# A folded query weight, squares on ScalarE and norm rows on GpSimd in a two-layer block

## The diff under test

The first three products of `attention1` become two. Before, normalized rows were transposed, multiplied by the query weight, biased and scaled, and multiplied by the keys. Now the raw rows of `x` are transposed and multiplied by `keys_in`, which holds the centring of the norm, the query weight, the scale and the keys; the norm's inverse and the bias's share (`key_bias`) come in by one operation of VectorE for each batch. Three products and three copies by ScalarE make these tables once, in the places of `keep_warm` matmuls or beside them. For the second group the subtraction of the maximum is the bias of the tanh, and three of the elementwise steps go from VectorE to ScalarE. The norm rows of the first layer's experts (group 1) and of `experts1` (both groups) go from VectorE to GpSimd. In the loop the steps of group 1 stand one to three chunks earlier, and the two reciprocals stand a chunk apart.

```diff
+  def pool_rows(self, nc, pool, g, out):
+    pool.wait_ge(self.steps.sem, self.steps.upto(g))
+    for t in range(self.n):
+      nc.gpsimd.tensor_scalar(out[:, t, :], self.tile(g, t), self.mean(g, t), self.inverse(g, t),
                   ALU.subtract, ALU.mult).then_inc(self.rows.sem, 1)

...
 W3_STEPS = CH // 2
-W3_LOOPS = (7, 8, 9, 13, 13, 14, 15, 16, 17, 18, 20, 21)
+W3_LOOPS = (11, 11, 12, 13, 14, 15, 16, 17, 18, 19, 20, 21)
...
           pool.wait_ge(small_ready.sem, 4)
-          pool.wait_ge(a_norm.rows.sem, a_norm.rows.upto(g))
+          pool.wait_ge(a_norm.turned.sem, a_norm.turned.upto(g))
+          pool.wait_ge(a_norm.steps.sem, a_norm.steps.upto(g))
...
+        nc.gpsimd.memset(half_one[:, 1:2], -1.0).then_inc(tables_zeroed.sem, 1)
+        pool.wait_ge(const_in.sem, 32)
+        nc.gpsimd.tensor_scalar(centre[:, :], ident, 1.0, -1.0 / D, ALU.mult, ALU.add)\
+          .then_inc(tables_zeroed.sem, 1)
         pool.wait_ge(tables_zeroed.sem, 1)
...
         f_norm.pool_inverse(nc, pool, 1, exponent)
-        pool.wait_ge(f_norm.rows.sem, f_norm.rows.upto(1))
+        f_norm.pool_rows(nc, pool, 1, f_xn[:, 1, :, :])
...
         b_norm.pool_inverse(nc, pool, 0, exponent)
-        pool.wait_ge(b_norm.rows.sem, b_norm.rows.upto(0))
+        after_attention0(pool)
...
         piece_low_(small + 7)
-        for i in range(5):
+        for i in range(W3_FIRST):
           w3_low_(i)
         b_norm.pool_inverse(nc, pool, 1, exponent)
-        for i in range(5, W3_STEPS):
+        pool.wait_ge(b_norm.turned.sem, 1)
+        b_norm.pool_rows(nc, pool, 1, b_xn[:, :, :])
+        for i in range(W3_FIRST, W3_STEPS):
           w3_low_(i)
         for n in SPLIT:
...
         def a_turned_rows(g):
           if g:
-            act.wait_ge(q1_made.sem, g)
+            act.wait_ge(s_made.sem, g)
           a_norm.scalar_full(nc, act, g, bank_p, a_xt[:, :])

-        def a_queries(g):
-          act.wait_ge(q1_made.sem, g + 1)
-          if g == 0:
-            act.wait_ge(small_ready.sem, 4)
-          if g:
-            act.wait_ge(s_made.sem, g)
-          nc.scalar.activation(qt[:, :], bank_p[:, 0:GT], ACT.Identity, bias=bqs[:, :], scale=D ** -0.5)\
-            .then_inc(q1_ready.sem, 1)
+        def fold_weight():
+          act.wait_ge(fold_made.sem, 1)
+          nc.scalar.mul(wc[:, :], bank_c[:, 0:D], TANH_SCALE * D ** -0.5).then_inc(fold_ready.sem, 1)
+
+        def fold_keys():
+          act.wait_ge(fold_made.sem, 2)
+          nc.scalar.copy(keys_in[:, :], bank_z[0][:, 0:AS]).then_inc(fold_ready.sem, 1)
+
+        def fold_bias():
+          act.wait_ge(fold_made.sem, 3)
+          nc.scalar.copy(key_bias[:, :], bank_z[1][:, 0:AS]).then_inc(fold_ready.sem, 1)

...
-            nc.scalar.activation(ex1[:, :, :], ss1[:, :, :], ACT.Tanh, scale=TANH_SCALE)\
-              .then_inc(ex1_tanh.sem, 1)
+            for t in range(NB):
+              nc.scalar.activation(ex1[:, t, :], ss1[:, t, :], ACT.Tanh, bias=top[:, t:t + 1])\
+                .then_inc(ex1_tanh.sem, 1)
+            act.wait_ge(ex1_tanh.sem, NB)
+            act.wait_ge(tables_zeroed.sem, 6)
+            nc.scalar.activation(ss1[:, :, :], ex1[:, :, :], ACT.Identity, bias=half_one[:, 0:1],
+                      scale=-0.5).then_inc(ex1_steps.sem, 1)
           else:
-            nc.scalar.activation(ex1[:, :, :], ss1[:, :, :], ACT.Exp).then_inc(ex1_ready.sem, 1)
+            nc.scalar.activation(ex1[:, :, :], ss1[:, :, :], ACT.Exp, scale=1 / TANH_SCALE)\
+              .then_inc(ex1_ready.sem, 1)
+
+        def a_unfold():
+          act.wait_ge(ex1_steps.sem, 1 + NB)
+          nc.scalar.activation(ex1[:, :, :], ss1[:, :, :], ACT.Square, bias=half_one[:, 1:2])\
+            .then_inc(ex1_steps.sem, 1)
+          act.wait_ge(ex1_steps.sem, 2 + NB)
+          nc.scalar.activation(ex1[:, :, :], ex1[:, :, :], ACT.Square).then_inc(ex1_steps.sem, 1)

         def a_turned(g):
...
-            nc.scalar.mul(bqs[:, :], lcol("bq"), D ** -0.5).then_inc(small_ready.sem, 1)
+            nc.scalar.mul(bqs[:, :], lcol("bq"), TANH_SCALE * D ** -0.5).then_inc(small_ready.sem, 1)
...
         tail_high(0)
         front_turned(1)
+        fold_keys()
         tail_tanh(0)
         front_tanh(1)
+        fold_bias()
...
...
         router0.scalar_exp(nc, act, 1)
         after_attention0(act)
         a_turned_rows(0)
-        a_queries(0)
...
-          if n == 11:
+          if n == 9:
             a_exps(1)
...
-          if n == 8:
+          if n == 6:
             a_turned_rows(1)
-          if n == 9:
-            a_queries(1)
-          if n == 13:
+          if n == 11:
+            a_unfold()
+          if n == 12:
             a_turned(1)
-          if n == 19:
+          if n == 17:
             b_high(1)
...

-        def a_rows(g):
-          if g:
-            dve.wait_ge(a_norm.turned.sem, g)
-          a_norm.vector_rows(nc, dve, g, a_xn[:, :, :])
-
         def a_shift(g):
-          scores = bank_p[:, 0:NB * S].rearrange("t (b s) -> t b s", b=NB)
           dve.wait_ge(s_made.sem, g + 1)
-          nc.vector.tensor_reduce(top[:, :], scores, AX.X, ALU.max).then_inc(s_top.sem, 1)
-          dve.wait_ge(s_top.sem, g + 1)
+          dve.wait_ge(a_norm.steps.sem, a_norm.steps.upto(g))
+          dve.wait_ge(fold_ready.sem, 3)
           if g:
             dve.wait_ge(ex1_ready.sem, g)
-          nc.vector.tensor_tensor(ss1[:, :, :], scores,
-                      top.rearrange("t (b o) -> t b o", o=1).to_broadcast([T, NB, S]),
-                      ALU.subtract).then_inc(ss1_ready.sem, 1)
-
-
-        def a_halve():
-          dve.wait_ge(ex1_tanh.sem, 1)
-          nc.vector.tensor_scalar(ss1[:, :, :], ex1[:, :, :], -0.5, 0.5, ALU.mult, ALU.add)\
-            .then_inc(ex1_steps.sem, 1)
+          for t in range(NB):
+            b = g * NB + t
+            nc.vector.scalar_tensor_tensor(out=ss1[:, t, :], in0=bank_p[:, t * S:(t + 1) * S],
+                           scalar=a_norm.inverse(g, t), in1=key_bias[:, b * S:(b + 1) * S],
+                           op0=ALU.mult, op1=ALU.add).then_inc(s_steps.sem, 1)
+          dve.wait_ge(s_steps.sem, s_steps.upto(g, NB))
+          if g:
+            nc.vector.tensor_reduce(top[:, :], ss1[:, :, :], AX.X, ALU.max, negate=True)\
+              .then_inc(ss1_ready.sem, 1)
+          else:
+            nc.vector.tensor_reduce(top[:, :], ss1[:, :, :], AX.X, ALU.max).then_inc(s_steps.sem, 1)
+            dve.wait_ge(s_steps.sem, s_steps.upto(g))
+            nc.vector.tensor_tensor(ss1[:, :, :], ss1[:, :, :],
+                        top.rearrange("t (b o) -> t b o", o=1).to_broadcast([T, NB, S]),
+                        ALU.subtract).then_inc(ss1_ready.sem, 1)

         def a_invert(t):
           dve.wait_ge(ex1_steps.sem, 1)
           nc.vector.reciprocal(ss1[:, t, :], ss1[:, t, :]).then_inc(ex1_steps.sem, 1)

-        def a_unfold():
-          dve.wait_ge(ex1_steps.sem, 1 + NB)
-          nc.vector.tensor_scalar(ex1[:, :, :], ss1[:, :, :], -1.0, None, ALU.add).then_inc(ex1_steps.sem, 1)
-          for k in range(2):
-            dve.wait_ge(ex1_steps.sem, 1 + NB + k + 1)
-            nc.vector.tensor_tensor(ex1[:, :, :], ex1[:, :, :], ex1[:, :, :], ALU.mult)\
-              .then_inc(ex1_steps.sem, 1)
-
         def a_totals(g):
           if g:
-            dve.wait_ge(ex1_steps.sem, 6)
...
           gated0(e)
-          if e == 4:
-            front_rows(1)
...
         after_attention0(dve)
-        a_rows(0)
...
         gated0(E0 + 3)
-        b_rows(0)
...
           for k in range(len(SUMS)):
             if sum_end(k) - 1 in due(n - 1, DOWN_LAG):
               add_sum(k)
-          if n == 12:
-            a_invert(1)
-
...
             a_norm_(1)
-          if n == 7:
-            a_rows(1)
+          if n == 8:
+            a_shift(1)
+          if n == 9:
+            a_invert(0)
           if n == 10:
-            a_shift(1)
-          if n == 11:
-            a_halve()
-            a_invert(0)
+            a_invert(1)
           if n == 12:
-            a_unfold()
+            a_totals(1)
           if n == 13:
-            a_totals(1)
+            a_residual(1)
           if n == 14:
-            a_residual(1)
-          if n == 15:
             b_norm_(1)
           if n == 18:
-            b_rows(1)
-          if n == 20:
             b_low(1)
-          if n == 21:
+          if n == 19:
             b_logits(1)
           for k in router_steps[1:]:
...
             pe.wait_ge(r_ready.sem, n - 1)
+          if n == E0:
+            pe.wait_ge(fold_ready.sem, 3)
...

         def a_turn(g):
           pe.wait_ge(dn_ready.sem, dn_ready.upto(g))
-          a_norm.tensor_turn(nc, pe, g, bank_p, a_xn, ident)
-
-        def a_queries(g):
+          pe.wait_ge(f_done.sem, f_done.upto(g))
+          for t in range(NB):
+            last = nc.tensor.transpose(bank_p[:, t * D:(t + 1) * D], x[:, g * NB + t, :], ident)
+          last.then_inc(a_norm.turned.sem, 1)
+
+        def a_scores(g):
```

(98 more changed lines are left out.)

## What the kernel has to compute

```python
x = x + tanh(g_xattn[0]) * attention0(layernorm(x), ctx)   # 16 heads
x = x + tanh(g_ffn[0])   * experts0(layernorm(x))          # 8 experts, top 2
x = x + tanh(g_xattn[1]) * attention1(layernorm(x), ctx)   # one head, below
x = x + tanh(g_ffn[1])   * experts1(layernorm(x))          # SwiGLU, 8 experts, top 4, and a shared one
# attention1, D = 128, 128 queries and 77 keys a batch:
qp = q @ Wq.T + bq;  kp = k @ Wk.T + bk;  vp = v @ Wv.T + bv
out = softmax(qp @ kp.T / sqrt(D)) @ vp
```

## Baseline

| | before |
|---|---|
| time, median of 3 | 136.58 us (136.5 to 136.79) |
| profiled execution, its own time | 136.4 us |
| its span on the slowest core | 133.6 us |
| TensorE matmuls busy | 123.5 us (92%) |
| VectorE busy | 104.1 us (78%) |
| ScalarE busy | 82.7 us (62%) |
| GpSimd busy | 72.1 us (54%) |
| TensorE's share of the chain that ended last | 77% |
| VectorE's and ScalarE's share of it | 12% and 6% |
| mean granted clock | 0.996 to 1.0 on the eight cores |

### Profiler output for the unedited kernel

The page is one execution under the profiler, slowest core; times in us unless marked ns, Lnnn a source line. Parts: engine busy times, 40 slices in busy tenths (PEclk is TensorE's granted clock), DMA queues, the critical chain, the costliest instruction groups (busy, mean ns, idle before and its releaser), DMA issues.

```text
span 133.6 us, 3251 instructions; the slowest of 8 cores (133.0 to 133.6 us)
## 1 busy us (share of the span) xinstructions
PE 123.5 (92%) x1049; PEld 98.5 (74%) x1049; DVE 104.1 (78%) x355; ACT 82.7 (62%) x205; POOL 72.1 (54%) x90
## 2 busy tenths in 40 slices
PE   6986999999899899988999999988999999999992
PEld 2364787787677476654667898978998899999981
DVE  1488999999899863496787799699889968877572
ACT  3043599998857795665865656646654386667730
POOL 8505677989434669922470062913563156566730
PEclk9999999999999999999999999999999999999998
DMA  3657899100008089500000000000000010000001
GB/s 117 161 123 201 240 327 346 66 0 2 5 0 234 2 237 255 138 2 0 5 0 0 0 0 0 5 5 0 0 5 0 0 39 5 2 5 0 0 2 39
DMA packets 5074, 8.57 MB, mean 64 GB/s; under 512 B 671, under 2 KB 2848, under 8 KB 5058
## 3 DMA queue, kind: packets, MB, share of 16 engines
q1 hardware_dynamic: 4834, 8.16, 20.8%
q0 software_dynamic: 80, 0.14, 0.8%
q10 hardware_dynamic: 144, 0.07, 0.2%
HBM read 8.25 MB, written 0.26 MB: 64 GB/s over the span
## 4 chain that ended last, share of the span: by engine, by line
PE 77%; DVE 12%; ACT 6%; issue 3%; DVEq 0%; ACTq 0%
PE bank L1737 13%; PE bank L308 7%; PE bank L309 7%; PE bank L307 7%; PE bank L1419 6%; PE bank L1582 5%; PE bank L1430 4%; PE bank L1441 4%; PE bank L1565 2%; ACT a_p L740 2%; PE bank L1492 2%; ACT a_p L737 1%; PE bank L141 1%; PE bank L1708 1%; PE bank L1553 1%
## 5 line engine op out<-in xcount | busy, mean ns | idle before, releaser
L849 ACT ACTIVATE si<-bank 128x256 f32<-128x256 f32 x48 | 18.5, 385 | 15.0 <-PE bank L309 13.8
L1190 DVE TENSOR_TENSOR gated<-bank,si 128x256 f32<-128x256 f32 x48 | 20.1, 418 | 6.6 <-ACT si L849 6.4
L640 POOL TENSOR_TENSOR agl<-gated,agh 128x256 f16<-128x256 f32 x22 | 14.7, 669 | 12.1 <-ACT agh L859 11.8
L625 POOL TENSOR_TENSOR a_p<-a_p 77x512 f16<-77x512 f32 x13 | 14.8, 1154 | 2.3 <-ACT a_p L740 2.0
L1737 PE MATMUL bank<-l_w,gated 128*128 128x128 f32 x104 | 15.8, 276 | 0.1
L1737 PEld LDWEIGHTS bank<-l_w,gated 128*128 128x128 f32 x104 | 13.6, 191 | 0.6 <-DVE x L1216 0.3
L1419 PE MATMUL bank<-idle 128*128 128x512 bf16 x37 | 12.8, 461 | 1.2 <-DVE idle L1253 1.2
L308 PE MATMUL bank<-xl,w2h 128*128 128x256 f16 x48 | 13.1, 273 | 0.0
L308 PE MATMUL bank<-xl,w1h 128*128 128x256 f16 x48 | 13.1, 272 | 0.0
L309 PE MATMUL bank<-xh,w1h 128*128 128x256 f16 x48 | 13.1, 272 | 0.0
L307 PE MATMUL bank<-xh,w1l 128*128 128x256 f16 x48 | 13.1, 272 | 0.0
(11 more groups left out here) (230 smaller groups left out, 342.7 us busy)
## 6 DMA issues: line engine op xcount, KB each, us to landing
ring<-in_w SPq DMA_DIRECT2D x8, 384.0 KB, 8.2
l_w<-in_w SPq DMA_DIRECT2D x4, 384.0 KB, 7.0
wf<-in_wf SPq DMA_DIRECT2D x1, 526.5 KB, 4.9
ring<-in_ws SPq DMA_DIRECT2D x2, 256.0 KB, 7.5
we<-in_ws SPq DMA_DIRECT2D x1, 512.0 KB, 8.5
a_wa<-in_wa SPq DMA_DIRECT2D x3, 128.0 KB, 4.1
wl<-in_wl SPq DMA_DIRECT2D x1, 265.0 KB, 5.5
x<-in_x SPq DMA_DIRECT2D x1, 256.0 KB, 3.3
```

Source lines behind the costliest of these rows:

```text
L625: nc.gpsimd.tensor_tensor(p2[:, u % 4, :], p32[:, u % 2, :], p1[:, u % 4, :], ALU.subtract)\
L640: nc.gpsimd.tensor_tensor(agl[:, n % HALVES, :], ag[:, n % SLOTS, :], agh[:, n % HALVES, :], ALU.subtract).then_inc(ag_low.sem, 1)
L849: nc.scalar.activation(si[:, n % 2, :], bank_h1[n % 2][:, 0:GT], ACT.Silu).then_inc(si_ready.sem, 1)
L1190: nc.vector.tensor_tensor(out, bank_h2[n % 2][:, 0:GT], si[:, n % 2, :], ALU.mult)\
```

## Measured

Slower: a run takes 0.62% more time than it did.

| | before | changed |
|---|---|---|
| time, median (6 runs each) | 136.45 us | 137.31 us (137.05 to 137.62) |
| ratio to before, 95% interval | | 1.0062 (1.0042 to 1.0082) |
| span of the profiled execution, slowest core | 133.6 us | 134.4 us |

The account below looks back on a forecast made before the run. TensorE was taken to bound the loop, a chain of small steps over TensorE, ScalarE and VectorE the first layer's expert stages. 1.3 us less 0.15 plus 0.15 gave 1.3 us saved: 135.3 us, range 134.5 to 136.3.

Parts of the forecast that it names:

- the removed query product: In the chunk loop: group 1's query product, which held TensorE from 84.40 to 84.83, goes, saving about 0.43 us.
- the 0.87 us wait: At chunk 12: the exponentials' transposes no longer wait for VectorE's last squaring, saving 0.87 us.
- the transposes of x at chunk 6: Right behind chunk 6: the turn waits for rows of x written until 80.62, a new wait of about 0.15 us.
- the fold's products: Before the loop: 308-column products, some 0.7 us each, with ScalarE's copy delay what follows by most of a microsecond.
- also hands norm rows to GpSimd: Before the loop: VectorE gives norm rows to GpSimd, a reason for perhaps 0.2 us gained in a stage counted as even.
- a gain of 0.15 us: Stage before the loop: counted as even, perhaps 0.2 us gained, and entered in the sum as 0.15 us.
- The way to the other side: Fold costs the stage 1 us; ScalarE and VectorE waits hold up chunks' Silu and product: 136.9 us; chance of slower 0.09.
- the 1.15: In the loop: 1.3 us from the removed query product and the ended squaring wait, less the new 0.15 us wait.

## Afterwards

### Why the prediction was wrong

The main cause of the slowdown is the part of the change that moves the norm rows ahead of `experts1` from VectorE to GpSimd. With both groups' rows put back on VectorE and all the rest of the change kept, the kernel took 135.54 us, 0.71% (95% interval 0.45 to 0.97%) under the kernel before; with them on GpSimd it is 0.62% over. In all the rows on GpSimd cost some 1.8 us, in three places:

- Ahead of the loop, 0.53 us. GpSimd takes 0.79 us for a row tile that VectorE does in about 0.34, and TensorE's transpose waited 0.42 us for it. From the first layer's product behind the fold's to chunk 0 the changed kernel took 15.58 us, and 15.05 with the rows back on VectorE; the kernel before took 15.88, and 16.42 with the rows on GpSimd.
- At chunks 17 to 20, 0.27 us: 6.21 us with the rows on GpSimd, whose second row TensorE's transpose waited for, and 5.94 with them on VectorE. There they were lengthened themselves by GpSimd's subtractions (1.04 us for the two); with the rows on VectorE and no subtraction beside them (0.59 us) the four chunks took 5.53 us.
- At chunk 21, 1.0 us. GpSimd, behind by its 1.59 us of rows, was still making the low parts of the weight `w3` by subtractions when VectorE came to the router's comparisons. VectorE's operations with two inputs in SBUF took 0.75 and 0.64 us instead of 0.28 and 0.17, and a gate product of TensorE waited 0.84 us. With the subtractions held back until behind the comparisons, and nothing else altered, the chunk took 1.21 us instead of 2.25.

The last two are an interaction: the kernel before with the same rows on GpSimd and all steps in their old places took 136.95 us and lost nothing in the loop. Besides the rows, the change has the comparisons two chunks earlier and leaves GpSimd nine subtractions behind the rows instead of seven; these two were not tried apart.

On this the Trainium skill, SBUF — State Buffer, section "Who interferes with whom", says that VectorE's second read port is GpSimd's only one and is locked for a whole instruction, so that a VectorE instruction with two SBUF inputs, or a `tensor_scalar` in its two-port mode, and a GpSimd instruction that reads SBUF exclude each other, while a reduction doesn't take part. The trace agrees: inside the same stretch of subtractions VectorE's reduction right ahead of the comparisons took 0.17 us, as in the kernel before, and its product with one operand in PSUM 0.42 us, as elsewhere.

Point by point:

- That the removed query product would give 0.43 us of the loop: right. The chunk that held it took 1.54 us, and 1.10 without.
- That the 0.87 us wait for the last squaring would go: half right. The chunk with the exponentials' transposes behind it (13 before, though the prediction called it 12, and 12 now) took 2.41 us before and 1.93 now, 0.48 less; TensorE still waits 0.39 us, now for ScalarE's second square. The second reciprocal, a chunk behind the first, ended at 87.71 us, and ScalarE's two squares (0.42 and 0.33 us) then took until 88.53, just ahead of the transposes at 88.59.
- That the transposes of x at chunk 6 would bring a new wait of 0.15 us: the gap is there, but it isn't new. They start 0.63 to 0.64 us behind the product ahead of them, and 0.61 to 0.63 before, where such products follow each other in 0.45. The chunk with them took 1.55 us, and 1.61 before, when it was chunk 8.
- That the fold's products would delay the first layer's stage by most of a microsecond and make it even: even it was (0.09 us), but for another reason. The fold's product delayed the one behind it by 0.32 us: from the start of the product ahead the step was 1.09 us before and 1.41 now. From there to chunk 0 the changed kernel took 0.30 us less than the kernel before, and with the rows back on VectorE 0.83 less. The gain was there; GpSimd's rows took 0.53 us of it, and the fold's product 0.32.
- The step that failed is the half sentence that VectorE "also hands norm rows to GpSimd", counted within a gain of 0.15 us. They cost some 1.8 us. Those rows stand on the way from the norm to TensorE's transposes, and no price for them on GpSimd was put in the sum; nor was the fixed order of GpSimd, full of subtractions, followed past the place where the rows were put in, to the operations of VectorE that these lengthen. The sum ended at chunk 12; the loss begins at chunk 17.
- The way to the other side that was named, ScalarE and VectorE waiting for each other around tanh, reciprocals and squares, is not the one that came: between the starts of chunks 6 and 17, where those steps stand, the changed kernel gained 0.98 us, against the 1.15 that the prediction's terms there add up to.

Even without its GpSimd rows the change gave 0.97 us and not 1.3. Part of the rest is at chunks 17 to 20, which the prediction's sum doesn't reach: with the rows on VectorE they took 5.94 us against 5.40 in the kernel before.

Left open: how these 0.97 us divide between the fold, the moved squares and the earlier places; none was tried alone. Whether the first layer's rows on GpSimd (group 1 of its experts) cost or save anything was not tried either; the transposes that use them started at 51.54 us on the changed kernel's slowest core and at 51.64 on that of the kernel before.

### What to carry to other kernels

An operation moved to a less busy engine is priced by that engine's time for it and by what waits behind it, not by the busy share: here GpSimd was 54% busy, and 0.79 us instead of 0.34 stood on the chain. Before giving GpSimd more, or moving VectorE's steps earlier, lay its stretches of SBUF reads beside VectorE's short two-input steps: here such steps lasted about as long as the GpSimd operation that they met (0.64 and 0.75 us beside subtractions of 0.67). Holding GpSimd back is no cure by itself: it freed chunk 21 and lost 0.5 us at chunks 22 to 26. And follow a sum of moved steps to the last engine that they touch; here a lead of 1.08 us at chunk 17 was gone by chunk 22.

### What the runs showed of the hardware

- GpSimd's `tensor_scalar` of 128x128 float32 with two per-partition scalars took 0.79 us each time (784 to 801 ns, the six of the changed kernel), more than its own subtraction of twice as many elements, 0.67 us; VectorE took 0.34 us free.
- VectorE's short steps lasted about as long as the GpSimd operation that they met: its 16-column subtraction took 0.64 us while GpSimd's subtractions of 0.67 us followed each other without a gap, and 0.16 us where they had gaps of about half a microsecond. GpSimd's own operations did not get longer (677 ns in the mean in the changed kernel, 674 in the kernel before).
- Replacing some of the warming matmuls left the granted clock of the profiled execution at 1.000 on all eight cores.
